# A recurrent scan on one core: the loop over its tiles written out

## The chip, the core and the metric

The kernel runs on one core of a Trainium2 chip. Times are device microseconds (us) of one execution, lower is better. The core has five engines with a program each: TensorE (PE; PEld is its weight load), VectorE (DVE), ScalarE (ACT), GpSimd (POOL) and SyncE (SP), which issues most DMAs. They meet only through semaphores. TensorE's clock has two levels, 1.2 and 2.4 GHz; the profile gives the granted clock as a share of the higher one.

## What is computed

One layer: a gated delta-rule attention over 4096 positions, then a mixture of experts, each with a residual and a layer norm. The time goes to the scan of the attention and to the experts. Per head (8 heads, keys of 64, values of 128):

```python
def step(S, ins):
    q_t, k_t, v_t, a_t, b_t = ins
    read = jnp.einsum('bhk,bhkv->bhv', k_t, S)
    err = read - v_t
    S = a_t[:, :, None, :] * S - b_t[:, :, None, None] * k_t[..., None] * err[:, :, None, :]
    o_t = jnp.einsum('bhk,bhkv->bhv', q_t, S)
    return (S, o_t)
...
x = _layernorm(x + _L0_attn_ref(x, ...), axis=-1)
x = _layernorm(x + _L0_ffn_ref(x, ...), axis=-1)
```

## The kernel before

Two stages run one after the other. `attention` covers the first 3.46 ms or so, `experts` the rest.

`attention` cuts the 4096 positions into 16 tiles of 256 (`NT`, `TT`). A tile has 8 chunks (`NS`) of 32 positions, and a chunk has 4 blocks of 8 positions. So a tile has 32 slots, one per block, numbered 0 to 31 (`s`). In each slot the chain of the scan advances by one block: VectorE solves it (`solve_block`: L870 and L872 for the first block of a chunk, L875 and L879 for the others, then L882 to L897), TensorE transposes the solution (L628), ScalarE copies it out of PSUM (`rows`, L457), and TensorE multiplies it with the cross grams (L636), whose result the next solve reads. In slot 3, 7 and so on of a tile the state is updated as well (L652, L905) and read for the next chunk (L621). L642 on TensorE is a product that nobody reads; it stands there to keep TensorE busy (`busy`, with the table `FILL`).

Around the chain lie, in the same slots, the projections and convolutions of the next tile (`pre_slot`) and the norm, gate and output projection of the tile before (`post_slot`). Tile 0 has no tile before it, tile 15 has no next one.

Every engine has a program of its own, written by a `body(tile, par, pre, post)`. The function `tiles(eng, body)` says how the sixteen bodies are laid out: tile 0 is written out, then a hardware loop (`Fori`) of seven rounds holds two tiles (1 and 2, 3 and 4, up to 13 and 14), then tile 15 is written out. `par` is the parity of the tile, which chooses the half of each double buffer. It has to be known when the program is written, and for that reason a round holds two tiles. In the loop the tile's number is a register. All counts that waits compare with (`n + 1 + CR` and the like) and all addresses in DRAM (`ds(u * TT, TT)`) are computed from it there by register instructions. In tile 0 and tile 15 they are constants. All five engines have the loop, each with its own branch at L186, and they don't meet at it.

The second stage has a loop of the same kind (`routed_tiles`, L1104) of eleven rounds with two tiles each. It stays as it is.

Of the kernel before, what the change touches and what calls it, by code (L numbers as in the profile page):

```python
# [19 lines left out]
NT = T // TT  # L20
# [25 lines left out]
def attention(nc, io, dram, logits_all):  # L46

    ctx = ExitStack()
    with ctx:
# [132 lines left out]
            return st[0] * NS + st[2]  # L182

        def tiles(eng, body):
            body(0, 0, True, False)
            with eng.Fori(0, NT // 2 - 1) as i:  # L186
                body(i * 2 + 1, 1, True, True)
                body(i * 2 + 2, 0, True, True)
            body(NT - 1, 1, False, True)

        def slots_of(tile, par, pre):
            for c in range(NS):
# [6 lines left out]
        def _(sp):  # L199
# [67 lines left out]
            grams((0, 0, 0))  # L267
            grams((0, 0, 1))
            tiles(sp, body)
            sp.wait_ge(gate_ps, (NT - 1) * H)  # L270
            load_post(NT - 1)
# [4 lines left out]
        def _(pool):  # L276
# [113 lines left out]
            for x in (decays_in, d0_in, w_in, inv_in, nq_in, o_in, uz_in, or_in):  # L390
                pool.sem_inc(x, CR)
            prepare((0, 0, 0))
            tiles(pool, body)
            query_sums(NT * NS - 1)
            outputs(NT * NS - 1, 1, NS - 1, (NS - 1) % 2)

        @block.scalar
        def _(act):
# [163 lines left out]
            cross_grams((0, 0, 0))  # L562
            key_rows((0, 0, 0))
            tiles(act, body)
            for s in range(20):
                post_slot(NT - 1, 1, s)
# [1008 lines left out]
```

## Time and profile before

| | us |
|---|---|
| median of 3 runs | 4688.21 (4686.55 to 4692.6) |
| the profiled execution | 4689.3 |
| its span, first to last instruction | 4687.5 |
| mean granted clock of TensorE in it | 0.913 |
| busy PE / DVE / POOL / ACT | 4046.4 / 3371.0 / 3148.5 / 1881.8 |

The busy times are shares of the whole span; waiting, register, branch and semaphore instructions are not in them. In the rows further down "q" behind an engine's name marks its sequencer, and "<-" in square brackets names what ended the idle time before an instruction. "Issue" there means that nothing which the profile shows released it.

### The profile page before, as it was taken

Reading aid. Unit: us, or ns where it says so; the run is one execution under the profiler, and the core shown is the slowest. Engines: PE = TensorE matmul, PEld = TensorE weight load, DVE = VectorE, ACT = ScalarE, POOL = GpSimd, SP = SyncE. Lnnn points to the kernel's source line nnn. Section 1 sums busy time; section 2 is a strip of 40 time slices with the busy share of each in tenths; the row PEclk is TensorE's granted clock in tenths of the full one; section 3 lists DMA queues with packets and bytes.
Section 4 is the critical chain, followed back from the end, with each engine's and each line's share of the span. In section 5 each row is a group of like instructions: output and inputs, shape, how many; then the busy total and the mean of one; then the engine's idle time right before and its main releaser. Section 6 shows DMA issues by size and latency. Waiting matters only on the chain. (4 is left out here: it accounts for less than half of the span.)

```text
span 4687.5 us, 75237 instructions
## 1 busy us (share of the span) xinstructions
PE 4046.4 (86%) x20890; PEld 3020.8 (64%) x20890; DVE 3371.0 (72%) x8843; ACT 1881.8 (40%) x4065; POOL 3148.5 (67%) x3640
## 2 busy tenths in 40 slices
PE   4688888888888898888888898888866999999998
PEld 2566565656566565666666565656545888888887
DVE  2577777877777787877777787877745577677767
ACT  3244544535354444535444453535322233333322
POOL 1676776766776767676767676676737676777662
PEclk7698998988999999999988999998968999999999
DMA  4222222232323232323222222232313233333322
GB/s 170 88 83 84 90 81 93 78 98 76 99 80 96 78 96 78 95 81 90 86 95 80 86 87 85 89 96 82 93 51 142 86 117 121 107 121 116 121 90 86
DMA packets 187142, 441.74 MB, mean 94 GB/s; under 512 B 84072, under 2 KB 92648, under 8 KB 176368
## 3 DMA queue, kind: packets, MB, share of 16 engines
q1 hardware_dynamic: 180592, 420.40, 28.0%
q0 software_dynamic: 6144, 16.79, 1.1%
q8 instruction: 150, 2.46, 0.2%
q14 instruction: 256, 2.10, 0.2%
HBM read 394.15 MB, written 42.99 MB: 93 GB/s over the span
## 5 line engine op out<-in xcount | busy, mean ns | idle before, releaser
L642 PE MATMUL bank<-wo,ident 128*128 128x256 f32 x2398 | 758.7, 436 | 33.0 <-DVE XQ L850 33.0
L1445 DVE TENSOR_TENSOR e_hs<-e_g,e_hs 128x512 fp32r<-128x512 f32 x248 | 504.3, 2034 | 170.4 <-ACT e_hs L1329 170.4
L642 PEld LDWEIGHTS bank<-wo,ident 128*128 128x128 f32 x2398 | 478.3, 217 | 145.2 <-DVE XQ L850 51.4
L291 POOL TENSOR_TENSOR R<-R 128x128 f32<-128x128 f32 x128 | 83.9, 656 | 678.0 <-ACT R L426 678.0
L1206 POOL TENSOR_TENSOR e_w<-e_raw,e_one 128x2048 fp32r<-128x2048 f32 x75 | 295.2, 3936 | 255.4 <-PE dn L1286 247.6
L922 DVE SCALAR_TENSOR_TENSOR acc<-bank,taps,acc 128x256 f32<-128x256 f32 x768 | 369.8, 481 | 119.1 <-ACT acc L462 97.5
L457 ACT COPY uT<-bank 128x256 f32<-128x256 f32 x512 | 189.8, 371 | 639.8 <-PE bank L628 639.6
L628 PE MATMUL bank<-ident,UF 128*128 128x128 f32 x1024 | 237.0, 317 | 236.7 <-DVE UF L897 231.6
L1267 PE MATMUL up<-e_xs,e_w 128*128 128x512 f32 x992 | 394.5, 398 | 13.5 <-issue 11.7
L1329 ACT CAST e_hs<-e_g 128x512 fp32r<-128x512 f32 x248 | 154.0, 621 | 625.9 <-DVE e_g L1443 625.9
L628 PEld LDWEIGHTS bank<-ident,UF 128*128 128x128 f32 x1024 | 129.6, 156 | 410.5 <-DVE UF L897 294.3
L636 PE MATMUL bank<-Gx,uT 128*128 128x64 f32 x1536 | 271.8, 304 | 141.3 <-ACT uT L457 132.8
L1268 PE MATMUL up<-e_xs,e_w 128*128 128x512 f32 x992 | 390.5, 394 | 0.0
L1269 PE MATMUL up<-e_xs,e_w 128*128 128x512 f32 x992 | 390.0, 393 | 0.0
L636 PEld LDWEIGHTS bank<-Gx,uT 128*128 128x128 f32 x1536 | 222.2, 208 | 259.8 <-ACT uT L457 257.9
L1208 POOL TENSOR_TENSOR e_w<-e_raw,e_w 128x2048 fp32r<-128x2048 f32 x75 | 366.7, 4889 | 5.9
L856 DVE TENSOR_TENSOR UF<-UF,bank 128x64 f32<-128x64 f32 (+2 forms) x384 | 110.3, 287 | 305.0 <-PE bank L628 304.3
L337 POOL TENSOR_TENSOR Nq<-Gq,R 128x1024 f32<-128x1024 f32 x128 | 314.3, 2455 | 0.0
L1284 PE MATMUL dn<-e_w,e_hs 128*128 128x256 f32 x992 | 283.9, 286 | 28.8 <-DVE e_hs L1445 28.5
L1443 DVE TENSOR_TENSOR e_g<-e_g,up 128x512 f32<-128x512 f32 x248 | 168.4, 679 | 173.8 <-PE up L1269 172.5
L1286 PE MATMUL dn<-e_w,e_hs 128*128 128x256 f32 x992 | 280.2, 282 | 0.0
L1285 PE MATMUL dn<-e_w,e_hs 128*128 128x256 f32 x992 | 279.6, 282 | 0.0
(221 smaller groups left out, 10805.6 us busy)
## 6 DMA issues: line engine op xcount, KB each, us to landing
Gk<-gram_d SPq DMA_DIRECT2D x128, 1024.0 KB, 6.8
Gq<-gram_d SPq DMA_DIRECT2D x128, 1024.0 KB, 8.9
e_raw<-in_w SPq DMA_DIRECT2D x75, 1024.0 KB, 4.9
e_xr<-xg_d SPq DMA_DIRECT2D x23, 512.0 KB, 5.7
yg_d<-e_ys SPq DMA_DIRECT2D x23, 512.0 KB, 6.5
xg_d<-PN SPq DMA_DIRECT2D x15, 768.0 KB, 10.1
xT<-in_xT SPq DMA_DIRECT2D x17, 256.0 KB, 5.9
xt<-in_x SPq DMA_DIRECT2D x16, 256.0 KB, 6.3
```

The lines of the kernel that those rows point to most:

```text
L337: tt(Nq[:, b, :, 16:48].rearrange("p n (t j) -> p n j t", t=4), g[:, :, :, 4:8], R9[:, :, 1:9, 5:9], ALU.mult).then_inc(nq_in, 1)
L628: k = tr(ut_out[:, g, :], UF[:, b, 4 * g:4 * g + 4, :].rearrange("p h t -> p (h t)"), ident[:, :])
L636: k = mm(bank[1][:, 64 * g:64 * g + 64].rearrange("p (y t) -> p y t", t=CH), uT[:, g, :], gx[:, g, :, CH * (i + 1):CH * (i + 2)], start=Tr ...
L642: mm(bank[1][:, 256:512], ident[:, :], wo[:, 0, :], start=True, stop=True)
L922: i = stt(acc[:, f % 2, :], pf[f % 2][:, k:k + TT], taps[:, f, k:k + 1], acc[:, f % 2, :], ALU.mult, ALU.add)
L1206: pool.tensor_tensor(w[:, 0, :], raw[b][:, :], one[:, :].to_broadcast([P, DC * FF]), ALU.mult).then_inc(w_hi, 1)
L1208: pool.tensor_tensor(w[:, 1, :], raw[b][:, :], w[:, 0, :].bitcast(F32), ALU.subtract).then_inc(split, 1)
L1267: pe.matmul(ps[:, :], w[:, 0, cols], xs[b][:, 0, c, :], start=c == 0, stop=False)
L1268: pe.matmul(ps[:, :], w[:, 0, cols], xs[b][:, 1, c, :], start=False, stop=False)
L1269: m = pe.matmul(ps[:, :], w[:, 1, cols], xs[b][:, 0, c, :], start=False, stop=c == DC - 1)
L1284: pe.matmul(o, h_hi, w2[i][:, 0, cols], start=f == 0 and q % 2 == 0, stop=False)
L1445: tt(hs[:, f % 3, 1, :], g[:, f % 2, :], hs[:, f % 3, 0, :].bitcast(F32), ALU.subtract).then_inc(lo_in, 1)
```

## The change

The function `tiles` no longer makes a loop. It calls the body for all sixteen tiles, so each engine's program holds them one behind the other, with the tile's number as a constant:

```diff
         def tiles(eng, body):
-            body(0, 0, True, False)
-            with eng.Fori(0, NT // 2 - 1) as i:
-                body(i * 2 + 1, 1, True, True)
-                body(i * 2 + 2, 0, True, True)
-            body(NT - 1, 1, False, True)
+            for t in range(NT):
+                body(t, t % 2, t < NT - 1, t > 0)
```

The arguments of each tile are the same as before. Register arithmetic and the branch at L186 are gone from the scan, and lines below it move up by 3. On no engine do matmuls, vector instructions, activations, table loads or DMAs change their number or their order.

On VectorE the end of the loop's body and what follows in the program looked like this before (numbers are places in the engine's program; L870 after the branch is the start of tile 15, and the same line starts the body to which the branch goes back):

```order
2342 L927 REGISTER_ALU
2343 L928 REGISTER_ALU
2344 L933 TENSOR_TENSOR bv<-sil,bank 128x256
2345 L186 REGISTER_ALU
2346 L186 COMPARE_AND_BRANCH
2347 L870 TENSOR_TENSOR bank<-T,bank 128x64
2348 L872 TENSOR_TENSOR bank<-bank,bv 128x64
2349 L882 TENSOR_TENSOR P<-INV,bank 128x128
```

In the changed program the end of tile 2 and the start of tile 3 stand directly behind each other (L930 is L933 of before, L867 is L870):

```order
1404 L833 TENSOR_REDUCE gsm<-P 128x32
1405 L902 TENSOR_TENSOR S<-SD,bank 128x512
1406 L930 TENSOR_TENSOR bv<-sil,bank 128x256
1407 L867 TENSOR_TENSOR bank<-T,bank 128x64
1408 L869 TENSOR_TENSOR bank<-bank,bv 128x64
1409 L879 TENSOR_TENSOR P<-INV,bank 128x128
```

What moved away is the branch and the register instructions; the vector instructions on both sides are the same.

## Rows read from the trace of the kernel before

**Rows 1.** The page: busy us, share of the span, instructions, by engine.
```profile
PE 4046.4 (86%) x20890; PEld 3020.8 (64%) x20890; DVE 3371.0 (72%) x8843; ACT 1881.8 (40%) x4065; POOL 3148.5 (67%) x3640
```

**Rows 2.** Busy time by tile (0, 4, 7), cut at the first L457; sum of 0 to 14.
```profile
core 0: us, PE busy (x) PEld busy (x) DVE busy (x) ACT busy (x) POOL busy (x), PEclk, DMA share, GB/s
125.20:339.90 214.70, 173.04 (x797) 125.03 (x797) 147.58 (x476) 79.77 (x185) 145.06 (x209) 0.76 0.25 80
...
971.24:1184.56 213.32, 185.38 (x921) 130.36 (x920) 159.84 (x505) 96.11 (x217) 147.91 (x210) 0.90 0.29 86
...
1600.83:1805.52 204.69, 178.25 (x921) 125.76 (x920) 160.02 (x505) 95.92 (x217) 144.64 (x207) 0.93 0.28 88
...
sum 3146.39, PE 2723.43 PEld 1917.57 DVE 2388.15 ACT 1422.74 POOL 2202.66; mean PE 181.56 PEld 127.84 DVE 159.21 ACT 94.85 POOL 146.84
```

**Rows 3.** VectorE: first solve of tile 2 and tile 3; its waits in the scan.
```profile
545.98 0.23 DVE L870 TENSOR_TENSOR bank<-T,bank 128x64 f32<-128x64 f32 x1 [1.08 <-PE bank L621]
...
755.73 0.23 DVE L870 TENSOR_TENSOR bank<-T,bank 128x64 f32<-128x64 f32 x1 [2.87 <-issue]
...
DVE bank L870 <- issue: 16.3, 6, 2.9
```

**Rows 4.** The branches: scan (L186), expert stage (L1104); ns min/median/max.
```profile
L186 DVEq COMPARE_BRANCH  x7: 55/63/72, 752.1 to 3266.5; - x7
...
L186 PEldq COMPARE_BRANCH  x7: 83/3808/5044, 752.8 to 3267.3; - x7
...
L1104 PEldq COMPARE_BRANCH  x11: 76/208/237, 3766.8 to 4490.9; - x11
```

**Rows 5.** Last L457 to next tile's first: six branches, seven none, into tile 15.
```profile
sum 54.80, PE 36.66 PEld 27.68 DVE 32.20 ACT 2.23 POOL 49.69; mean PE 6.11 PEld 4.61 DVE 5.37 ACT 0.37 POOL 8.28
...
sum 51.82, PE 42.10 PEld 31.60 DVE 38.52 ACT 2.60 POOL 47.08; mean PE 6.01 PEld 4.51 DVE 5.50 ACT 0.37 POOL 6.73
...
3264.31:3271.59 7.28, 5.99 (x33) 4.51 (x32) 4.84 (x17) 0.37 (x1) 6.95 (x8) 1.00 0.45 146
```

**Rows 6.** Slots 0 to 12 of tiles 6, 15; slots 20 to 23 of tiles 0, 1.
```profile
1390.93:1469.53 78.60, 66.69 (x345) 44.62 (x345) 56.53 (x182) 31.30 (x80) 57.66 (x82) 0.93 0.35 102
3271.59:3350.02 78.43, 66.49 (x345) 44.74 (x344) 56.20 (x183) 31.29 (x81) 57.64 (x82) 0.93 0.33 101
...
260.49:288.25 27.76, 24.71 (x124) 17.42 (x124) 21.78 (x68) 17.37 (x37) 18.29 (x26) 0.94 0.14 30
469.15:496.89 27.74, 24.73 (x124) 17.43 (x123) 21.89 (x69) 17.36 (x36) 18.28 (x26) 0.94 0.27 79
```

**Rows 7.** Slots 0-8: tiles 5, 11, sum behind branches; tiles 6, 10, sum without.
```profile
1184.56:1238.67 54.11, 44.59 (x232) 29.86 (x231) 37.75 (x123) 23.78 (x61) 37.91 (x54) 0.94 0.35 108
...
2431.60:2491.34 59.74, 50.29 (x232) 34.26 (x232) 37.46 (x123) 23.80 (x61) 38.37 (x55) 0.83 0.33 98
...
sum 339.60, PE 282.57 PEld 190.34 DVE 225.04 ACT 142.81 POOL 228.79; mean PE 47.10 PEld 31.72 DVE 37.51 ACT 23.80 POOL 38.13
...
1390.93:1446.91 55.98, 45.89 (x232) 29.95 (x232) 37.47 (x122) 23.91 (x60) 39.03 (x56) 0.91 0.36 105
...
2221.89:2281.51 59.62, 50.56 (x232) 34.32 (x232) 37.57 (x122) 23.79 (x60) 40.09 (x56) 0.83 0.33 101
...
sum 463.29, PE 384.67 PEld 255.88 DVE 299.97 ACT 190.82 POOL 318.33; mean PE 48.08 PEld 31.98 DVE 37.50 ACT 23.85 POOL 39.79
```

**Rows 8.** Slots 9 to 30, sums of the same six and eight tiles.
```profile
sum 863.80, PE 771.12 PEld 550.28 DVE 701.72 ACT 430.23 POOL 602.41; mean PE 128.52 PEld 91.71 DVE 116.95 ACT 71.70 POOL 100.40
...
sum 1151.10, PE 1027.27 PEld 732.25 DVE 938.28 ACT 573.92 POOL 804.36; mean PE 128.41 PEld 91.53 DVE 117.29 ACT 71.74 POOL 100.54
```

**Rows 9.** Packets of instruction queues: tile 14; one round; ten expert rounds.
```profile
q8 instruction: 8, 0.13, 0.3%
...
q8 instruction: 17, 0.28, 0.3%
q14 instruction: 34, 0.28, 0.2%
...
q14 instruction: 3, 0.02, 0.0%
```

## Prediction

> **What bounds the kernel now.** I read the page's busy shares first: TensorE (PE) is busy 86% of the span, VectorE (DVE) 72%, GpSimd 67% [rows 1], so no engine is saturated. The busy share by tile comes next [rows 2]. From its first row copy at 125.2 us to the first copy of tile 15 the scan takes 3146.39 us; without tile 0 (214.70) that leaves 2931.69 us for tiles 1 to 14, a mean of 209.4 us. The change touches only these fourteen. In one of them DVE is busy about 160 of 210 us and PE 180 to 185, yet neither runs through: the scan is a serial chain (VectorE solves a block, TensorE transposes the result, ScalarE copies it, TensorE multiplies it with the cross grams, VectorE solves the next block), four times per chunk, 32 times per tile. Whatever delays one link delays the end. So I look for what the loop does to that chain: at its back-edges, and in the register arithmetic that its body needs for each wait.
>
> **The boundary with a branch.** The `Fori` has seven rounds of two tiles, so each engine takes the branch six times (ahead of tiles 3, 5, 7, 9, 11, 13) and falls through once (ahead of tile 15). The boundaries in between, ahead of tiles 2, 4 and so on, are already written out inside the body, so the trace has both kinds. Ahead of tile 3 VectorE is idle 2.87 us before it starts the first block solve (L870), and nothing that the profile shows released it; ahead of tile 2 it is idle 1.08 us, and TensorE's state reads end that [rows 3]. The list of waits has six such unreleased waits, 16.3 us together, longest 2.9 [rows 3]. 16.3 - 6 x 1.08 = 9.8 us is what VectorE loses. The branch instructions say how this comes about: VectorE's own lasts 63 ns, but the code behind it comes late; TensorE's takes 3.8 us in the median and up to 5.0 when taken, and 83 ns the one time it falls through [rows 4]. In the loop of the expert stage, whose branch jumps over far fewer instructions, TensorE's takes 0.2 us [rows 4]. While TensorE branches, VectorE is solving, so that most of TensorE's 3.8 us is covered. What arrives on the chain is read best on its own step: the stretch from the tile's last row copy to the next tile's first is 54.80 us in the six with a taken branch, 51.82 us in the seven written out [rows 5]. 54.80 - 6 x 51.82 / 7 = 54.80 - 44.42 = **10.4 us**. It agrees with the 9.8 of VectorE alone; I take 10.4. Nothing new can be late there in the changed program: the written-out boundaries show what follows when the branch is absent.
>
> The trace shows the branch itself as 63 ns on VectorE, and up to 5.0 us on TensorE [rows 4]. The Trainium skill ("Advanced Engine Details and Errata", Control Flow Timing) gives a compare-and-branch about 108 ns; by that alone six of them would be worth 0.6 us, and the trace disagrees for a jump this far. The skill's page "Runtime: NRT & Kernel Launch" (Instruction fetch mechanics) says why: a taken branch whose target isn't in the engine's small window of code has to fetch it first. By that rule the sum would be what the rows give, and the trace agrees with it.
>
> **Register arithmetic.** Inside the loop nearly each wait is against a count computed from the loop's index (two of them stand in the order shown above); in the written-out program they are constants. Tile 15 is already made of constants, and its slots 0 to 12 have the same work as a loop tile's. They take 78.43 us at a granted clock of 0.93; tile 6, at the same clock, takes 78.60 [rows 6]. That is 0.17 us. The last slot, ahead of the constants of tile 15, takes 7.28 against 7.40 [rows 5]: 0.12 more. Slots 20 to 23 of tile 0 (constants) take 27.76 and those of tile 1 (registers) 27.74 [rows 6]: nothing. So 0.29 us per tile, times 14: **4 us**. The sequencers work ahead of their engines and hide nearly all of it. For slots 13 to 19 there is no twin of constants; their bounds are 0 and the same rate as in slots 0 to 12 (7 x 0.17 / 13 = 0.09 us, 1.3 us in all).
>
> **What the clock takes back.** The granted clock falls to its lower level (1.2 GHz) for short stretches in every tile, and where it does so changes the time of the first slots a lot. The first nine slots of the six tiles behind a taken branch take 339.60 / 6 = 56.6 us, those of the eight behind a written-out boundary 463.29 / 8 = 57.9 [rows 7]; the remaining 22 slots are equal (863.80 / 6 = 144.0 and 1151.10 / 8 = 143.9) [rows 8]. So an interrupted tile has been 1.3 us faster at once after the interruption. If that is a consequence of the pause, 6 x 1.3 = 7.9 us of the gain is given back; if it is chance, nothing. Single tiles lie between 54.11 and 59.74 behind a branch and between 55.98 and 59.62 behind none, so they overlap, and I take half: **+4 us**, with 0 and 7.9 as ends.
>
> **Code.** What must be fetched does not grow. Two queues carry instructions; by its blocks I take q8 for TensorE's and q14 for the other engines'. In the 210 us of tile 14 q8 has 8 packets; in a loop round, which is two tiles, q8 has 17 and q14 34; in ten rounds of the expert loop q8 has none and q14 3 [rows 9]. So the engines don't keep the scan's body today either: each round is fetched anew, while the small body of the expert loop is kept. Tile 15, which is straight code, runs as fast as the rest [rows 6]. A longer program costs space, not time. The other instructions stay in number and order, and SyncE only loses its registers. I count 0 for these, with no bound that a row would support on the bad side beyond the rivals below.
>
> **Sum.** -10.4 - 4 + 4 = -10.4 us; with the 1.3 us of slots 13 to 19 at half, -11. The profiled execution took 4689.3 us (4687.5 of span and 1.8 around it), 1.1 us over the median of 4688.2. 4689.3 - 11 = 4678.3 for that execution, 4677.2 for the median; I write **4677.5**. With the ends: boundary 9.8 to 10.4, registers 0 to 5.4, clock 0 to 7.9, so a saving of 1.9 to 15.8, and the clock may move by some us more in either direction: the runs of the unchanged kernel alone span 4686.6 to 4692.6. The forecast's own range is 4670 to 4684. A measurement of this kernel can tell about 0.2%, that is 9.4 us, so faster begins at 4678.8.
>
> **Rivals.**
> - *The pause is only moved.* The clock gives back all of 7.9 us and the constants save nothing: 4688.2 - 10.4 + 7.9 = 4685.7. A second way to it is that straight code also waits for its next block. For it speaks that the first slots behind a branch were faster; against it, that the tile's remainder is equal and that the written-out boundaries have no such wait. Chance 0.20.
> - *A good pattern of the clock.* Three tiles (5, 7, 9) start with nine slots in 54.1 us and tile 7 takes 204.69 us in all [rows 2, 7]. Without interruptions from outside the tiles may repeat one pattern; if half of them fall into this one, 7 x (209.4 - 204.6) = 33 us go beyond the rest: 4655. For it: equal patterns did occur again in the trace. Against it: the three stand behind taken branches. Chance 0.17, spread over 4645 to 4670.
> - *A bad pattern.* This one ends slower. Tile 4, behind a written-out boundary, takes 213.32 us with its branch [rows 2], so 211.5 without. If all fourteen repeat it, 14 x (211.5 - 209.4) = 29 us are added: 4717, less 4 for the constants, 4713. It decides from 209.4 + 9.4 / 14 = 210.1 us per tile: from there on the kernel is slower by more than can be missed. Against it: the eight tiles behind a written-out boundary have 57.9 + 143.9 + 7.4 = 209.2 us in the mean [rows 5, 7, 8]. Chance 0.08.
>
> **How the numbers follow.** The forecast has 0.55, of which 0.38 lies below 4678.8 and 0.17 above. Faster: 0.38 + 0.17 = 0.55. Within 0.2%: 0.17 + 0.20 = 0.37. Slower: 0.08. The range of 4662 to 4690 holds the forecast's range, the first rival with its ends, and a third of the good pattern; outside are most of the good pattern and the bad one, about 0.2.
>
> **What would show it.** In the changed kernel's trace: no branch in the scan, and no unreleased idle time of over 1.1 us before VectorE's first solve of a chunk (right for the first term; idle time of 2 us or more there every tile would prove the fetch theory wrong). All fifteen stretches from last to first row copy at 7.3 us (constants; at 7.4 the second term is wrong). First nine slots at 57.9 us in the mean, and low clock at the same places in each tile (the third term; 56.6 would say that nothing is given back). The forecast is wrong if the mean of tiles 1 to 14 isn't 208.6 us, give or take 0.5, or if the expert stage behind tile 15 changes by more than 1 us.

## The result, and the profile after

The changed kernel takes 4652.21 us (median of 3 runs, 4648.87 to 4663.49) against 4688.21: a ratio of 0.9927, with a 95% interval of 0.9905 to 0.9948. It is faster by 36 us, where the prediction had 10.7 us and a range that began at 4662.

The profiled execution has a span of 4650.5 us, 37.0 less than before. The page's busy times of the written-out kernel (columns as in [rows 1]):

```profile
PE 4020.8 (86%) x20890; PEld 3001.3 (65%) x20890; DVE 3363.6 (72%) x8843; ACT 1881.3 (40%) x4065; POOL 3147.4 (68%) x3640
```

The counts of instructions are those of [rows 1], and ScalarE and GpSimd have the same busy time within 1.1 us. TensorE does the same 20890 matmuls in 25.6 us less. That alone says that part of the gain is clock and not work.

By tile (0, 4, 13 and the sum of 0 to 14, cut as in [rows 2]; the line of the row copy is now L454). In these rows the figures are the window, its length in us, the busy us of PE, PEld, DVE, ACT and POOL, the granted clock, the DMA share and GB/s:

```profile
122.65:334.93 212.28, 171.25 (x797) 123.78 (x797) 147.36 (x476) 79.79 (x184) 145.06 (x209) 0.78 0.25 81
...
958.54:1163.37 204.83, 178.09 (x921) 124.38 (x920) 159.57 (x505) 95.87 (x217) 146.93 (x209) 0.93 0.29 89
...
2822.19:3025.18 202.99, 174.76 (x921) 122.72 (x920) 159.74 (x505) 95.75 (x216) 145.90 (x209) 0.95 0.27 89
...
sum 3109.25, PE 2696.67 PEld 1895.98 DVE 2380.65 ACT 1422.49 POOL 2202.01; mean PE 179.78 PEld 126.40 DVE 158.71 ACT 94.83 POOL 146.80
```

Tiles 1 to 14 take (3109.25 - 212.28) / 14 = 206.93 us in the mean; before it was 209.4. All of it but 2.3 us is in these fourteen: 14 x (209.41 - 206.93) = 34.7 us.

VectorE's first solve ahead of tile 3 (answers to the second row of [rows 3]), the VectorE timeline:

```profile
746.75 0.41 DVE L930 TENSOR_TENSOR bv<-sil,bank 128x256 f32<-128x256 f32 x1
748.15 0.23 DVE L867 TENSOR_TENSOR bank<-T,bank 128x64 f32<-128x64 f32 x1 [0.98 <-PE bank L618]
```

The idle time of 2.87 us has become 0.98, and TensorE's state reads (L618) end it. No branch stands in the scan any more.

The stretch from a tile's last row copy to the next tile's first (first, last, and the sum of all fifteen; answers to [rows 5]):

```profile
327.65:334.93 7.28, 5.99 (x33) 4.51 (x32) 5.79 (x17) 0.37 (x1) 6.53 (x9) 1.00 0.40 120
...
3224.62:3231.90 7.28, 5.99 (x33) 4.51 (x32) 4.76 (x17) 0.37 (x1) 6.95 (x8) 1.00 0.48 147
sum 109.21, PE 89.86 PEld 67.71 DVE 81.74 ACT 5.59 POOL 100.00; mean PE 5.99 PEld 4.51 DVE 5.45 ACT 0.37 POOL 6.67
```

All fifteen take 7.28 us (one 7.29), as tile 15's did before. From tile 1 on that is 109.21 - 7.28 = 101.93 against 54.80 + 51.82 + 7.28 = 113.90 [rows 5]: 12.0 us gone.

Slots 0 to 8, slots 9 to 30, and of these slots 9 to 15, each the sum of tiles 1 to 14:

```profile
sum 806.20, PE 669.83 PEld 445.75 DVE 519.92 ACT 334.59 POOL 556.76; mean PE 47.85 PEld 31.84 DVE 37.14 ACT 23.90 POOL 39.77
...
sum 1988.84, PE 1771.71 PEld 1263.24 DVE 1637.42 ACT 1002.90 POOL 1406.73; mean PE 126.55 PEld 90.23 DVE 116.96 ACT 71.64 POOL 100.48
...
sum 567.84, PE 524.11 PEld 383.06 DVE 481.33 ACT 198.60 POOL 482.38; mean PE 37.44 PEld 27.36 DVE 34.38 ACT 14.19 POOL 34.46
```

The first nine slots took 339.60 + 463.29 = 802.89 before [rows 7], so they are 3.3 us longer. Slots 9 to 30 took 863.80 + 1151.10 = 2014.90 [rows 8], so 26.1 us are gone from them. The prediction had between 1 and 2 there. Half of it is in slots 9 to 15. Of the kernel before, tile 1 (like nine of the fourteen), tile 5, and the sum:

```profile
398.72:439.39 40.67, 37.54 (x212) 27.40 (x211) 34.18 (x107) 14.20 (x36) 34.44 (x49) 1.00 0.25 77
...
1238.67:1282.29 43.62, 40.64 (x212) 29.45 (x211) 34.53 (x107) 14.19 (x36) 34.55 (x49) 0.92 0.25 72
...
sum 580.32, PE 537.06 PEld 390.52 DVE 480.52 ACT 198.69 POOL 482.40; mean PE 38.36 PEld 27.89 DVE 34.32 ACT 14.19 POOL 34.46
```

In five of the fourteen tiles (3, 5, 6, 8, 14) the clock fell to its lower level in slot 13, which made these seven slots 1.7 to 3.0 us longer. In the changed kernel the clock is 1.00 in all fourteen. That is most of 580.32 - 567.84 = 12.5 us. A second place is slot 17 (sum of tiles 1 to 14; before, then after):

```profile
sum 111.95, PE 106.75 PEld 82.69 DVE 79.68 ACT 58.35 POOL 67.64; mean PE 7.62 PEld 5.91 DVE 5.69 ACT 4.17 POOL 4.83
```

```profile
sum 102.67, PE 100.69 PEld 75.55 DVE 84.69 ACT 57.73 POOL 68.17; mean PE 7.19 PEld 5.40 DVE 6.05 ACT 4.12 POOL 4.87
```

Seven of the tiles before spent 9.0 us in it, all at a clock of 0.54; one does after. The third is slots 24 to 30: 637.94 before, 629.30 after. So of 34.7 us, 12.0 are the stretches, and the rest comes from where the clock falls, plus what constants save directly, which one trace can't separate.

The queues that carry instructions have fewer packets in the whole kernel (q8 150 before, q14 256 before):

```profile
q8 instruction: 137, 2.24, 0.2%
q14 instruction: 156, 1.28, 0.1%
```

So the written-out program fetches no more than the loop did. That q14 carries less goes with the 9765 instructions that are gone (75237 to 65472), nearly all of them register arithmetic.

### The profile page after: what moved, and what is told of

Same layout as the page of the kernel before. It is cut to its first block and busy times, and to the rows that moved or that the text cites. A ratio compares the mean times of both kernels' runs of the same rounds, so it can differ in the third digit from the quotient of the medians.

```text
span 4650.5 us, 65472 instructions
## 1 busy us (share of the span) xinstructions
PE 4020.8 (86%) x20890; PEld 3001.3 (65%) x20890; DVE 3363.6 (72%) x8843; ACT 1881.3 (40%) x4065; POOL 3147.4 (68%) x3640
## 5 line engine op out<-in xcount | busy, mean ns | idle before, releaser
L639 PE MATMUL bank<-wo,ident 128*128 128x256 f32 x2398 | 745.5, 430 | 33.0 <-DVE XQ L847 32.9
L639 PEld LDWEIGHTS bank<-wo,ident 128*128 128x128 f32 x2398 | 468.1, 212 | 141.7 <-DVE XQ L847 50.3
L454 ACT COPY uT<-bank 128x256 f32<-128x256 f32 x512 | 189.8, 371 | 610.8 <-PE bank L625 610.3
L625 PE MATMUL bank<-ident,UF 128*128 128x128 f32 x1024 | 225.8, 306 | 226.6 <-DVE UF L894 222.4
L1264 PE MATMUL up<-e_xs,e_w 128*128 128x512 f32 x992 | 393.8, 397 | 13.4 <-issue 11.7
```

Source lines behind the costliest of these rows:

```text
L625: k = tr(ut_out[:, g, :], UF[:, b, 4 * g:4 * g + 4, :].rearrange("p h t -> p (h t)"), ident[:, :])
L639: mm(bank[1][:, 256:512], ident[:, :], wo[:, 0, :], start=True, stop=True)
L1264: pe.matmul(ps[:, :], w[:, 0, cols], xs[b][:, 0, c, :], start=c == 0, stop=False)
```

## The experiments

Three questions: what do the branches cost, what do the registers cost, and how much of the result is the clock? The written-out kernel was run on its own three more times, since its first three runs (4649 to 4663) might be a draw.

All 21 runs of the written-out kernel span 4645.59 to 4690.88, median 4666.7, while 59 runs of the kernel before span 4673.22 to 4706.42, median 4687.4. Most of the spread of a kernel goes with its mean granted clock: over all kernels of the table below lines of one slope fit the runs, -3.28 us for each 0.001 of clock, with 2.8 us left over. The table gives each kernel's mean time and clock, and its distance from the written-out kernel "at one clock", that is with the clock's part taken out by that slope (intervals are 95%, by that fit). Of the 59 runs of before 56 have a clock on record.

| kernel | runs | mean us | mean clock | over written-out at one clock |
|---|---|---|---|---|
| before | 56 | 4688.4 | 0.9118 | 19.2 ± 1.4 |
| written out | 21 | 4666.5 | 0.9126 | 0 |
| one round of 14 tiles (e2) | 6 | 4656.0 | 0.9158 | 0.0 ± 2.6 |
| VectorE alone loops (e3) | 4 | 4760.7 | 0.8962 | 40.6 ± 4.0 |
| TensorE alone loops (e4) | 6 | 4653.1 | 0.9170 | 1.0 ± 2.7 |
| two rounds of six tiles (e5) | 12 | 4682.5 | 0.9118 | 13.4 ± 2.0 |
| six pauses (e6, e10) | 12 | 4645.3 | 0.9205 | 4.6 ± 2.4 |
| six long pauses (e11) | 6 | 4657.7 | 0.9197 | 14.4 ± 2.8 |
| VectorE alone, two rounds of six (e12) | 6 | 4723.4 | 0.9048 | 31.5 ± 2.9 |
| small delays (e13) | 9 | 4674.4 | 0.9138 | 11.7 ± 2.2 |
| before, slot 12 filled (e14) | 8 | 4716.4 | 0.9031 | 18.8 ± 2.8 |
| written out, slot 1 filled (e15) | 4 | 4633.7 | 0.9222 | -1.2 ± 3.4 |

The fit is no proof that time and clock are related as cause and effect: a kernel that waits more also leaves TensorE idle. It is a way of laying runs side by side.

**The written-out kernel again.** No edit.

> The changed kernel again, five rounds, beside the others of this call on one chip. Two theories stand. Branches: the six taken branches cost 10 to 12 us themselves, and they set the tiles' start against the clock in a costly way, which made up the rest of the 36 us. Registers: the constants shift the small gaps in front of TensorE's work, and this changes where its clock falls; the branches are worth their 10 to 12 us alone. A third: the clock's pattern is luck of the first profile. Both mechanisms expect 4648 to 4660 us again; luck expects a wide spread around 4670 us.

Measured: 4680.31 (4668.20 to 4690.88, 6 runs), ratio 0.9992 (0.9975 to 1.0008), so no difference from before, and above what any of the three theories expected. Tiles 10 and 11 of its trace:

```profile
2205.95:2414.26 208.31, 182.30 (x921) 128.37 (x920) 159.47 (x505) 95.92 (x216) 146.71 (x209) 0.91 0.29 87
2414.26:2622.41 208.15, 182.14 (x921) 127.91 (x920) 159.41 (x505) 95.82 (x217) 146.80 (x209) 0.91 0.29 87
```

Ten of its fourteen tiles take 208.15 to 208.33 us, the last eight among them: one pattern of low stretches, in slots 0, 1 or 2, 5, 17, 21, 25 and 29, repeats itself. The first trace has tiles from 203.0 to 208.6 without a pattern that lasts.

> The changed kernel a third time, on one chip with the next three. Its runs have had 4649 to 4663 us in one session and 4668 to 4691 in another. If the session decides, all six runs lie together again, anywhere between 4640 and 4685; if each execution draws anew, they spread over the whole of it. In either case slots 9 to 15 should take 40.5 us in each tile, never 43.5.

Measured: 4655.74 (4645.59 to 4678.23), ratio 0.9931 (0.9911 to 0.9951); its profiled execution, at 4678, has the repeating pattern.

> The changed kernel on the chip of the three others, as their partner: 4645 to 4690 us, mean clock 0.907 to 0.919, on the same line as before (4664 us at 0.913), slots 9 to 15 at 40.5 us in every tile.

Measured: 4669.04 (4653.63 to 4678.56), ratio 0.9947 (0.9928 to 0.9966), pattern as in e1. So one program takes 4646 to 4691 us, with a clock between 0.907 and 0.919. The three were on three chips, but on one chip the same program already moves by 23 to 33 us, so chips aren't needed to explain it (nor are they excluded). The first result was at the good end of it.

**Loop kept, registers gone.**

```diff
+            body(0, 0, True, False)
+            with eng.Fori(0, 1) as i:
+                for k in range(1, NT - 1):
+                    body(i * (NT - 2) + k, k % 2, True, True)
+            body(NT - 1, 1, False, True)
```

> The loop stays, but has one round with fourteen tiles: no taken branch, all counts still computed from registers. Branches: 4652 to 4658 us, like the written-out kernel plus at most 5 for the registers. Registers: 4673 to 4678 us, since only the 10 to 12 us of the branches go. My prediction on record, with its 4 us for registers and 4 given back by the clock, says 4681.

Measured: 4650.10 (4628.97 to 4681.59), ratio 0.9939 (0.9908 to 0.9971). The test missed its aim: a loop of one round has an index that is known, so its arithmetic was folded into constants: 65487 instructions run, 15 more than written out, and the program is the written-out one with a branch that falls through. As a near copy it adds 0.0 ± 2.6 at one clock.

**One engine loops.** The old `tiles` for one engine, the written-out one (`flat`) for all others. With VectorE alone in the loop:

```diff
-            tiles(pe, body)
+            flat(pe, body)
```

and the same for ACT, POOL and SP; in e4 VectorE has `flat` and TensorE keeps `tiles`.

> VectorE alone keeps the loop of two tiles (branches and registers), the four other engines are written out. Before its first solve behind a branch VectorE should again be idle 2.6 to 2.9 us. Branches: VectorE's branch is the one on the chain, so nearly all of the loss comes back, 4675 to 4688 us. Registers, on TensorE's side: the gaps in front of TensorE's work are those of the written-out kernel, so only the 10 us of the branches come back: 4660 to 4666 us.

Measured: 4760.69 (4752.54 to 4768.74), ratio 1.0163 (1.0145 to 1.0181): slower than the kernel in which all engines loop, by 76 us (4684.56 on the same chip), and far above both expected ranges. Its stretches are longer too (8.4 us in the mean), and so are slots 9 to 15 (43.6).

> TensorE alone keeps the loop. Its taken branch lasts 3.4 to 5.0 us, mostly while VectorE solves. Branches: at most 1 us per branch is left on the chain (in the kernel before the matmul behind the branch started 0.05 us after VectorE's result), so 4652 to 4660 us. Registers: the pattern of the clock of the kernel before comes back, 4668 to 4680 us, without any idle time of VectorE at the boundary.

Measured: 4650.70 (4638.51 to 4669.42), ratio 0.9933 (0.9911 to 0.9955): like the written-out kernel. The trace still has TensorE's branches, 83/5365/6484 ns, and behind them stretches such as these (into tiles 5 and 7):

```profile
1149.91:1159.96 10.05, 6.02 (x33) 4.51 (x32) 4.87 (x18) 0.38 (x2) 8.14 (x9) 0.99 0.48 146
...
1575.40:1584.85 9.45, 6.41 (x33) 4.64 (x33) 5.38 (x17) 0.37 (x1) 8.38 (x10) 0.95 0.37 114
```

That is up to 3.0 us over 7.28. It happens behind four of the six branches and adds 10.4 us, as much as all branches do in the kernel before. So TensorE's branches do cost time on the chain, and the expected "at most 1 us per branch" was wrong. What hides it is a second effect. Slots 3, 12 and 23 keep the upper clock in all of tiles 1 to 12 of these four traces and repeat within 0.03 us, so they can be compared across traces (median us; slot 31, which is the stretch, where it had full clock):

| | slot 3 | slot 12 | slot 23 | slot 31, without a branch |
|---|---|---|---|---|
| written out | 7.28 | 4.61 | 7.62 | 7.28 |
| registers on TensorE (e4) | 7.22 | 4.61 | 7.56 | 7.22 |
| registers on VectorE (e3) | 7.37 | 4.76 | 7.71 | 7.47 |
| registers on all engines (before) | 7.31 | 4.70 | 7.66 | 7.41 |

Slots 3 and 12 of tile 10, in the same order:

```profile
2218.09:2225.37 7.28, 6.09 (x33) 4.03 (x32) 4.42 (x15) 1.76 (x5) 2.83 (x5) 1.00 0.56 122
2274.74:2279.35 4.61, 4.17 (x20) 2.73 (x19) 3.74 (x16) 2.36 (x7) 2.61 (x4) 1.00 0.90 302
```

```profile
2225.50:2232.72 7.22, 6.12 (x33) 4.03 (x32) 4.37 (x15) 1.76 (x6) 2.82 (x5) 1.00 0.55 124
2281.99:2286.60 4.61, 4.19 (x20) 2.73 (x19) 3.80 (x15) 2.36 (x6) 2.62 (x4) 1.00 0.94 310
```

```profile
2278.09:2285.46 7.37, 6.08 (x33) 4.03 (x32) 4.42 (x15) 1.76 (x6) 2.82 (x5) 1.00 0.53 118
2337.90:2342.66 4.76, 4.16 (x20) 2.72 (x19) 3.89 (x15) 2.36 (x6) 2.77 (x4) 1.00 0.88 297
```

```profile
2238.99:2246.30 7.31, 6.12 (x33) 4.03 (x32) 4.45 (x16) 1.76 (x6) 3.20 (x5) 1.00 0.54 120
2299.46:2304.16 4.70, 4.19 (x20) 2.73 (x19) 3.89 (x16) 2.36 (x7) 2.71 (x4) 1.00 0.88 300
```

VectorE's registers make a slot up to 0.19 us longer, TensorE's make many slots 0.06 us shorter. Summed over the slots that have full clock in some tile of both kernels (28 or 29 of 32, medians of such tiles, against the four traces written out), a tile takes 1.51 us more than written out in e3, 0.72 less in e4 and 0.68 more in the kernel before. In e4 that is 14 x 0.72 = 10 us back, which evens out the 10.4. So the price of the registers lies with VectorE, while the stretch is made longer by either engine's branch. Why registers on TensorE shorten a slot isn't shown.

**Registers with one branch.** All engines but SyncE run two rounds of six tiles; tiles 0 and 13 to 15 are written out. Twelve tiles keep their registers, one branch is taken.

```diff
+            body(0, 0, True, False)
+            with eng.Fori(0, 2) as i:
+                for k in range(1, 7):
+                    body(i * 6 + k, k % 2, True, True)
+            for t in range(13, NT):
+                body(t, t % 2, t < NT - 1, True)
```

> The loop has two rounds of six tiles on TensorE, VectorE, ScalarE and GpSimd, and tiles 13 to 15 are written out (SyncE wholly). So twelve tiles count in registers and the branch is taken once instead of six times. The runs so far lie on two lines of time against mean granted clock: the written-out program has 4662 us at 0.913, the kernel before 4679. If the branches make the distance, this one lies 2 to 5 us over the written-out line (4664 to 4667 us at 0.913). If the registers make it, it lies at 4674 us or more at 0.913. Its clock: 0.912 to 0.913 as in the kernel before if registers set where the clock falls, free between 0.907 and 0.924 if the branches did.

Measured: 4682.42 (4661.83 to 4702.64, 12 runs), ratio 0.9982 (0.9965 to 0.9998). At one clock it lies 13.4 ± 2.0 over written out, and 5.8 ± 1.8 us below the kernel before. By this comparison most of the 19.2 us goes with the registers, since five of six branches are gone. Its trace says less: with full clock a tile takes 0.59 us more than written out, 7 us in twelve tiles. Its slots 9 to 15 in tiles 11, 12 (registers) and 13 (constants):

```profile
2491.31:2534.81 43.50, 40.63 (x212) 29.39 (x211) 34.50 (x107) 14.18 (x35) 34.56 (x49) 0.92 0.26 72
2699.10:2739.64 40.54, 37.55 (x212) 27.39 (x211) 34.19 (x107) 14.20 (x36) 34.42 (x49) 1.00 0.26 77
2907.49:2947.99 40.50, 37.41 (x212) 27.39 (x211) 34.28 (x107) 14.19 (x36) 34.36 (x49) 1.00 0.26 76
```

The fall in slot 13 is back, in eight of the twelve tiles with registers and in neither of the two with constants.

> VectorE alone has the loop, with two rounds of six tiles; the other engines are written out. One taken branch, registers on VectorE in tiles 1 to 12. If VectorE's registers cause the clock's fall in slot 13, slots 9 to 15 take 43 to 44 us in most of these twelve tiles and 40.5 in tiles 13 and 14, and the time is 4720 to 4755 us, like the kernel with VectorE's loop of two tiles (4761) less five branches of 1.5 to 2 us. If its branches made that time, this one is at 4665 to 4685.

Here VectorE alone has the two rounds of six. Measured: 4721.33 (4712.48 to 4736.75), ratio 1.0078 (1.0054 to 1.0101). Slots 9 to 15 of tiles 11 and 12 (registers) and 13 (constants; tile 14 has 40.53):

```profile
2527.85:2571.52 43.67, 40.50 (x212) 29.36 (x211) 34.16 (x107) 14.19 (x36) 34.54 (x49) 0.92 0.26 71
2739.35:2783.03 43.68, 40.50 (x212) 29.35 (x211) 34.30 (x107) 14.18 (x36) 34.57 (x49) 0.92 0.26 71
2950.58:2991.19 40.61, 37.46 (x212) 27.36 (x211) 34.44 (x107) 14.19 (x36) 34.50 (x49) 1.00 0.28 77
```

All twelve tiles with registers have the low clock there, and it is gone from the first tile with constants on, with one taken branch in the whole run. So here VectorE's registers bring it, not the branches. They don't do so alone: the kernel before has the same registers on VectorE and the fall in five tiles of fourteen, and e4, with constants on VectorE, has it in two (42.1 us).

**Where the registers delay VectorE.** One block solve of VectorE in the timeline of the kernel before (slots 12 and 13 of tile 5), and the same two places of the changed kernel:

```profile
1253.76 0.29 DVE L882 TENSOR_TENSOR P<-INV,bank 128x128 f32<-128x128 f32 x1
1254.17 0.29 DVE L886 TENSOR_REDUCE bank<-P 128x32 f32<-128x128 f32 x1
...
1258.09 0.21 DVE L850 TENSOR_TENSOR XQ<-T,bank 128x64 f32<-128x64 f32 x1
1258.30 0.23 DVE L879 TENSOR_TENSOR bank<-P,bank 128x64 f32<-128x64 f32 x1
```

```profile
1234.34 0.29 DVE L879 TENSOR_TENSOR P<-INV,bank 128x128 f32<-128x128 f32 x1
1234.66 0.29 DVE L883 TENSOR_REDUCE bank<-P 128x32 f32<-128x128 f32 x1
...
1238.56 0.21 DVE L847 TENSOR_TENSOR XQ<-T,bank 128x64 f32<-128x64 f32 x1
1238.70 0.22 DVE L876 TENSOR_TENSOR bank<-P,bank 128x64 f32<-128x64 f32 x1
```

From start to start the first pair takes 0.41 us before and 0.32 after, the second 0.21 and 0.14. So the first block of a chunk is 0.09 us longer with registers, and the second 0.07; over tiles 1 to 12 the medians are the same, and the third and fourth block lose 0.02 each. The timeline marks no wait at these places. A tile has eight chunks. If all of it arrived, the two larger delays would be 8 x 0.16 = 1.3 us a tile and 18 us in fourteen.

To put just that delay back into the written-out kernel, VectorE gets one reduction of 16 columns at each of the two places:

```diff
+                    if i == 1:
+                        dve.tensor_reduce(pad[:, 1:2], wo[:, 0, 0:16], X, ALU.add)
                     dve.wait_ge(solve, at(1))
...
                     dve.wait_ge(out_step, n * 2)
+                    dve.tensor_reduce(pad[:, 0:1], wo[:, 0, 0:16], X, ALU.add)
```

> The written-out program, constants all over. Where the registers delayed VectorE by 0.08 to 0.09 us per solve (ahead of the first reduction in the first block of a chunk, ahead of the addition in the second block) stands a reduction of 16 columns that nobody reads. If the delay is the cause, slots 9 to 15 take 42 to 44 us instead of 40.5 in most tiles, and the time rises by 20 us or more over the written-out program. If it is something else about registers, slots 9 to 15 stay under 41.2 us (two chunks of 0.2 to 0.3 us of delay) and the time rises by 2 to 6 us at the same clock.

Measured: 4676.74 (4662.70 to 4682.08, 9 runs), ratio 0.9969 (0.9954 to 0.9984). Its trace has 0.41 and 0.21 us at the two places, as meant. At one clock it lies 11.7 ± 2.2 over written out, between the two expected amounts (2 to 6, and 20 or more) and near e5 (13.4 ± 2.0, less 1.6 for its one branch, whose stretch took 8.86 us). So delays of under 0.1 us do cost this much. But the agreement with e5 is partly chance. Slots 3 and 12 of tile 10 take here

```profile
2221.85:2229.21 7.36, 6.09 (x33) 4.03 (x32) 4.50 (x16) 1.76 (x5) 2.82 (x5) 1.00 0.56 123
2281.53:2286.21 4.68, 4.16 (x20) 2.72 (x19) 3.81 (x16) 2.35 (x7) 2.69 (x4) 1.00 0.88 300
```

In slot 3 that is all of what VectorE's registers add (0.08 of 0.09), in slot 12 half (0.07 of 0.15), and with full clock a tile takes 0.96 us more, against 1.51 in e3. So the two delays explain about two thirds of VectorE's registers, and e13 lacks what TensorE's registers take off. The fall in slot 13 isn't explained at all: slots 9 to 15 stay at 40.7 us in all tiles. What in VectorE's registers brings that fall remains open.

**Pauses in place of branches.** A reduction of 1500 columns on VectorE, which nobody reads, ahead of tiles 3, 5, up to 13.

```diff
+                if tile in range(3, NT - 1, 2):
+                    dve.tensor_reduce(pad[:, tile:tile + 1], wo[:, :, :].rearrange("p h d -> p (h d)")[:, 0:1500], X, ALU.add)
```

> The written-out program, and VectorE reduces 1500 columns of a constant into a column that nobody reads, ahead of tiles 3, 5, 7, 9, 11 and 13: a pause of about 1.6 us where the branches were, with constants all over. If a taken branch costs just its pause, this lies 10 us over the written-out line (4672 us at a clock of 0.913), and the clock comes down to 0.913 if it is the pause that shifts the clock's falls. If the registers matter, the time stays 5 us or more under that of the kernel before at the same clock.

> The written-out program with a reduction of 1.71 us on VectorE ahead of tiles 3, 5, 7, 9, 11 and 13, again. Last time it had 4637 to 4649 us, under most runs of the written-out program, though each pause adds 0.55 us to its stretch. If it prevents the costly repetition of one pattern of the clock (208.2 us in tile after tile), it stays at 4635 to 4655 us and under e9; if it was luck of the session, it lies with e9 give or take 5.

Measured: 4646.32 (4636.78 to 4648.98) and 4644.61 (4629.43 to 4660.62), ratios 0.9905 (0.9889 to 0.9921) and 0.9913 (0.9888 to 0.9938). The stretch ahead of these tiles is 7.83 us instead of 7.28, 6 x 0.55 = 3.3 us in all, and still this kernel is 21 us faster in the mean than the written-out one, and e10 11 us in the median than e9 on the same chip. It was expected 10 us over the written-out line; at one clock it is 4.6 ± 2.4. Neither of its two traces enters the pattern of 208.2 us (the first repeats 205.8 and 207.2 for five tiles). Two such reductions of 1300 columns:

```diff
+                if tile in range(3, NT - 1, 2):
+                    for z in range(2):
+                        dve.tensor_reduce(pad[:, z * NT + tile:z * NT + tile + 1], wo[:, :, :].rearrange("p h d -> p (h d)")[:, 0:1300], X, ALU.add)
```

> As e10, with two reductions of 1300 columns (about 3.0 us together) in each of the six places: 1.8 us more than the wait that is there anyway, what a taken branch costs. If a branch is worth just its stretch, 7 to 8 us above e10 at the same clock. Together with constants this should still be 8 to 20 us faster than the kernel before, since slot 13's fall of the clock stays away; if it lands at 4684 or more, the pauses alone explain the kernel before, and registers nothing.

Measured: 4654.74 (4649.23 to 4672.07), ratio 0.9942 (0.9921 to 0.9962). The six stretches now take 9.0 us, 1.2 more than with one reduction; 6 x 1.2 = 7 us, and the mean grew by 12 (9.8 at one clock). So a pause costs its length at least, and its effect on the clock isn't lost: 0.9197 against 0.9205.

**Without filling.** `busy` and the product ahead of the state's update left out, in the kernel before and in the written-out one.

```diff
             def busy(k):
-                for _ in range(k):
+                for _ in range(0):
...
-                        mm(upd[:, 0:2, :].rearrange("p a v -> p (a v)"), ident[:, :], wo[:, 0, :], start=True, stop=True)
                         update(st)
```

The clock then is at its lower level in most of the scan (mean of the whole kernel 0.72).

> The kernel before without the products that nobody reads (all of `busy`, and the one ahead of the state update). TensorE should fall to its lower clock in nearly the whole scan, and the time be some 5 to 15% longer, with little spread, since no single fall decides any more. It is the partner of the next one; the difference of the two is the change without luck of the clock.

> The written-out program without the products that nobody reads. Branches 10 us and registers 4: it is 10 to 15 us faster than its partner, with nothing given back. If the registers cost more than that when the clock doesn't hide it, 20 us or more. If the clock alone made the gain, within 5 us.

Measured: 5139.12 and 5110.42 us (ratios to before 1.0939 and 1.0889). The stretch into tile 3 and tile 4 with the loop, then the one into tile 3 written out:

```profile
830.84:842.63 11.79, 5.13 (x18) 3.92 (x18) 5.72 (x17) 0.37 (x1) 8.62 (x10) 0.50 0.49 136
1075.17:1084.78 9.61, 5.14 (x18) 3.91 (x18) 5.73 (x17) 0.38 (x2) 8.62 (x10) 0.50 0.35 111
```

```profile
812.23:821.71 9.48, 5.11 (x18) 3.91 (x18) 5.66 (x17) 0.37 (x1) 8.63 (x10) 0.50 0.37 114
```

The medians differ by 28.7 us (four runs each, which spread by 36 and 32), and tiles 1 to 14 of the two traces by 28.5. In the stretches of these tiles it is 145.95 - 132.75 = 13.2 us, of which 11.5 stand behind the branches; 15.3 us lie in the other slots, 11.1 of them in slots 16 to 23, where even here the clock may have its part. This isn't the tuned kernel, but it points the same way: over 10 us for the branches, and more than 4 for the registers.

**A fall of the clock removed by hand.** In the kernel before, two more products that nobody reads in slot 12, ahead of the fall in slot 13.

```diff
-FILL = {0: 4, 2: 2, 4: 1, 6: 1, 7: 1, 13: 2, 14: 3, 15: 1, 16: 3, 17: 2, 18: 2, 19: 2, 21: 2, 22: 1, 23: 2, 25: 1, 26: 1, 27: 2, 28: 2, 29: 1, 30: 4, 31: 4}
+FILL = {12: 2, 0: 4, 2: 2, 4: 1, 6: 1, 7: 1, 13: 2, 14: 3, 15: 1, 16: 3, 17: 2, 18: 2, 19: 2, 21: 2, 22: 1, 23: 2, 25: 1, 26: 1, 27: 2, 28: 2, 29: 1, 30: 4, 31: 4}
```

> The kernel before with its loop, and two of the products that nobody reads added in slot 12 of each tile. If the fall of the clock in slot 13 is the cost, it stays away: slots 9 to 15 at 40.7 to 41 us in all tiles instead of 43.6 in five of fourteen, and the kernel is 5 to 13 us faster than the kernel before. If the fall is only a companion, slots 9 to 15 keep their time, or grow by the products (0.6 us each tile at most), and the kernel is not faster.

Measured: 4713.68 (4699.18 to 4737.14), ratio 1.0055 (1.0033 to 1.0076). The sums of slots 9 to 15 and of 16 to 23, tiles 1 to 14:

```profile
sum 573.07, PE 536.33 PEld 396.30 DVE 478.22 ACT 198.54 POOL 483.90; mean PE 38.31 PEld 28.31 DVE 34.16 ACT 14.18 POOL 34.56
...
sum 811.59, PE 714.17 PEld 513.60 DVE 637.85 ACT 470.51 POOL 512.77; mean PE 51.01 PEld 36.69 DVE 45.56 ACT 33.61 POOL 36.63
```

The first is 7.3 us better than before's 580.32: the fall in slot 13 is gone in 13 of 14 tiles. The second is 15 us worse (796.64 before), and slots 24 to 30 are 9 us worse. The falls moved on, and the expected gain of 5 to 13 us became a loss of 24. So the 12.5 us of slot 13 can't be booked to the change as they stand.

Then the same in the written-out kernel, in slot 1, where its repeating pattern has a fall:

```diff
-FILL = {0: 4, 2: 2, 4: 1, 6: 1, 7: 1, 13: 2, 14: 3, 15: 1, 16: 3, 17: 2, 18: 2, 19: 2, 21: 2, 22: 1, 23: 2, 25: 1, 26: 1, 27: 2, 28: 2, 29: 1, 30: 4, 31: 4}
+FILL = {1: 2, 0: 4, 2: 2, 4: 1, 6: 1, 7: 1, 13: 2, 14: 3, 15: 1, 16: 3, 17: 2, 18: 2, 19: 2, 21: 2, 22: 1, 23: 2, 25: 1, 26: 1, 27: 2, 28: 2, 29: 1, 30: 4, 31: 4}
```

> The written-out program with two more such products in slot 1. In its costly pattern the clock falls in slots 0, 1 and 2, and slots 0 and 2 take 5.5 and 7.4 us instead of 4.5 and 6.1. If the gap in slot 1 causes the fall, the nine first slots come down from 58.0 to 55.9 us and the kernel lies under e16 by 10 us or more; if not, it lies within 5 us of e16 or, by the products themselves, up to 10 over it.

Measured: 4632.35 (4629.64 to 4640.62), ratio 0.9875 (0.9860 to 0.9890). Tiles 5 and 6, and the sum of tiles 1 to 14 (the written-out kernel has 2906.19 there in e1 and 2909.66 in e16):

```profile
1166.96:1372.28 205.32, 178.24 (x925) 125.95 (x924) 159.53 (x505) 95.69 (x217) 146.68 (x209) 0.93 0.30 89
1372.28:1576.52 204.24, 178.38 (x925) 125.69 (x924) 159.32 (x505) 95.71 (x217) 146.74 (x209) 0.93 0.30 89
...
sum 2874.58, PE 2507.54 PEld 1770.16 DVE 2231.94 ACT 1339.82 POOL 2053.73; mean PE 179.11 PEld 126.44 DVE 159.42 ACT 95.70 POOL 146.69
```

It locks too, but into a pair of 205.3 and 204.2. This version beats both kernels: 37 us below the written-out kernel on the same chip (4669.04), with a spread of 11 us. At one clock it is the written-out kernel (-1.2 ± 3.4); its gain over that kernel is clock.

## Why the prediction was wrong

**The direction held.** Faster was the likeliest case, and both direct terms have the sign that was given. Pooled over all 21 runs the gain is 4688.4 - 4666.5 = 21.9 us, 0.47%, twice the 10.7 forecast, and that mean (4666.5) lies inside the range. The first three runs, 4652.21, lie outside.

**The branches (-10.4) were right.** At each start of a tile VectorE now waits 0.98 us, for TensorE's state reads, all fifteen stretches take 7.28 us, and 12.0 us left the stretches, 1.6 of it by constants. The pair without filling has 11.5. With 14 x 0.68 = 9.5 us for the registers, 10.4 makes 19.9, and the fit has 19.2 ± 1.4. Only e5 against before gives less: 5.8 ± 1.8 us at one clock, where five branches and the registers of two tiles should give about 10. Why isn't settled. One reading of the step was loose, without harm to the sum: the 3.8 us of TensorE's branch is the median of all seven, the one that falls through among them; the six taken ones take 3.4 to 5.0. Nor is the stretch VectorE's affair alone, as e4 shows.

**The registers (-4) are the step that failed: the term was mis-sized by a factor of two to three.** The step compared slots 0 to 12 of tile 6 and tile 15 at the same rounded clock of 0.93, and took 0.17 us [rows 6]. That reading holds. In the changed kernel, where both tiles are constants, tile 4 and tile 15 have that clock too:

```profile
958.54:1036.98 78.44, 66.47 (x345) 44.69 (x344) 56.24 (x182) 31.29 (x81) 57.69 (x82) 0.93 0.32 101
...
3231.90:3310.30 78.40, 66.44 (x345) 44.60 (x344) 56.21 (x183) 31.29 (x81) 57.68 (x82) 0.93 0.31 101
```

They differ by 0.04 us. What failed was to take so little for the rest of the tile. A pair of whole stretches hides gains and losses in one sum: with full clock slot 10 is 0.11 us shorter with registers on all engines, and slots 8, 11 and 12 are 0.09 to 0.10 longer. Slots 13 to 30 were put at nearly nothing, by the rate of slots 0 to 12 and by slots 20 to 23 of tile 0. In the traces slots 15, 16 and 28 alone are 0.09 to 0.10 us longer each in the median. A tile of before has 0.68 us more in all, 9.5 us in fourteen; e13 costs 11.7 ± 2.2 us at one clock, e5 less its branch 11.8, and the pair without filling has 15.3. The upper bound of the prediction, 5.4, lay below all four. The sentence that sequencers hide nearly all of the arithmetic was wrong for VectorE, whose two starts shown above are 0.09 and 0.07 us late in each chunk; that TensorE's registers give about 10 us back was not seen either. The delays could have been read in the trace of before, by comparing the solve of a loop tile with that of tile 15, instruction by instruction.

**The clock (+4 given back) had the wrong sign in the net.** The first nine slots behind no branch came out at 806.20 / 14 = 57.6 us, near the 57.9 forecast. But the term looked only at those slots. The pauses tell that a pause of 1.7 us ahead of a tile is worth more than it costs: e6 and e10 have 0.9205 of clock against 0.9126. So the written-out kernel did lose something by having no interruptions: it can lock into tiles of 208.2 us, as e1, e9 and e16 show. Something paid it back elsewhere. Registers on VectorE alone cost clock (0.9048 in e12), but registers on four engines don't show it (0.9118 in e5, as before), so what it was stays open. Net, the mean clock rose from 0.9118 to 0.9126, worth 2.7 us.

**The forecast's own range failed.** It allowed the clock "some us more in either direction", sized by three runs of before, which span 6 us. Over 59 runs that kernel spans 33 us, and the written-out one 45. In the means of the first comparison, 33.5 us, 19.2 are there at one clock, and 0.9157 against 0.9118 gives 3.9 x 3.28 = 12.8. So about a third of the first gain was the luck of those three runs. The sign that was named for a wrong forecast did show: tiles 1 to 14 take 206.9 us in the mean, where 208.6, give or take 0.5, was forecast. The rival of the good pattern (0.17, 4645 to 4670) had the right place for the first three runs, but not for its reason: no half of the tiles fell into one pattern of 204.7; single tiles at 203.0 to 206 lie among others at 208. Its 4655 took the 33 us off 4688; beyond the rest, as it said, they would have given 4644.5.

The Trainium skill ("TensorE: Matmul & The Clock Gate", Part 1) says of the slow matmuls at a kernel's start that their number varies from run to run, that they cost under 1% of a typical span, and that one shouldn't fit a count of them. No run here isolates the start. What the runs show is that the falls recur in every tile, and that runs of one program differ by 45 us, 1% of 4666 and more than the whole effect of the change.

**The rest.** "Code 0" held: the instruction queues carry fewer packets. "The expert stage changes by 1 us at most" held for this trace, 1227.5 to 1226.4 from the last row copy on, but not in general: of the sixteen traces of kernels with filling nine have about 1227 there and seven about 1236, whatever the kernel; e1 has 1236.3 and e16, the same program, about 1227. The 9 us are two levels of the clock in the last tile's norm and projection.

## What to carry to other kernels

Where engines wait for each other in a chain, compare single instructions from start to start between a part with register counts and one with constants: delays under 0.1 us that the timeline doesn't mark as waits came to about 12 us here. Change one engine's program at a time, and then compare parts that ran at one clock: a total that doesn't move can be a loss and a gain of 10 us each, as in e4. A kernel in which TensorE's clock falls in every tile has a spread of its own, which three runs don't show; take the range for a change from many runs, and compare changes at one clock beside the medians. Once the direct costs are gone, try one or two idle products at the first recurring fall: that was worth more (37 us) than the change itself, but in the other kernel and slot the same edit cost 24.

## What the runs showed of the hardware

- TensorE's taken branch takes 3.4 to 5.0 us at the back of two tiles, and the one at the back of six tiles (e5) 3.9 us, so the distance made no difference that shows. With TensorE alone in the loop it takes up to 6.5 us, and without filling 6.1 to 6.9. VectorE's instruction is 55 to 72 ns in all of them.
- Constants on TensorE and registers on VectorE together are worse (4723.4 and 4760.7) than registers on both (4682.5 and 4688.4). At full clock the parts nearly add up: in slot 3 VectorE's registers add 0.09 us and TensorE's take 0.06 off, and registers on all engines add 0.03. So the kernel with registers on VectorE alone lacks what TensorE's give back. Its clock is lower too (0.8962 and 0.9048 against 0.9118), with slot 13 as one place of the falls; why isn't shown.
- One program on one input repeats a pattern of low clock for eight tiles on end, whose times agree within 0.2 us, and in another execution doesn't enter it at all.
